# Prefix products ahead of the attention, routing inside it, and shares worked out in two halves

## The diff under test

The prefix products of all 29 tiles are made ahead of the loop, in 15 pairs, and copied by ScalarE to SBUF. GpSimd multiplies them by their share in the loop, and TensorE adds that part through an identity product in the place of the prefix product; the sum with h moves from GpSimd to VectorE. The shares are worked out for tiles 0 to 14 and then 15 to 28; the loop begins when the first half is there, and the second half's last steps stand in the loop. Variances and roots are taken in five groups of units. Scaling goes to GpSimd for units 0 to 23, inside the loop from turn 7 on, with transposes and logits one and two turns later. The gate steps of the first group are in the loop; of the second group two steps are in the loop, eight behind it, eight in the first round of the expert products. The diff, cut to its core:

```diff
+GATE_TAIL = 10
+LN_GROUPS = [(0, 4), (4, 11), (11, 18), (18, 24), (24, 29)]
+BY_POOL = 24
+PRE_PAIRS = (29 + 1) // 2
+HIGH_IT = 6
+HALVES = [(0, 15), (15, 29)]
...
+def scale_plan():
+
+    at, free = {}, 0
+    for a, b in LN_GROUPS[:-1]:
+        free = max(free, b + 3)
+        for u in range(a, b):
+            at[u] = free
+            free += 1
+    return at
+
+
+SCALE_IT = scale_plan()
+SCALED = {i: u for u, i in SCALE_IT.items()}
+TURNED = {i + 1: u for u, i in SCALE_IT.items()}
+LOGIT = {i + 2: u for u, i in SCALE_IT.items()}
+FIRST_GATE = SCALE_IT[GROUPS[0][1] - 1] + 3
+SECOND_GATE = SCALE_IT[GROUPS[1][1] - 1] + 3
+SHARES_IT = FIRST_GATE + 11
...
-    places = [(m, e) for m in range(5) for e in (1, 3, 7)]
+    places = [(0, 5), (0, 6), (0, 7)] + [(m, e) for m in range(1, 5) for e in (1, 3, 7)]
...
+            def prefix_sums(n):
+
+                if n >= 3:
+                    pe.wait_ge(s["f_pre"], n - 2)
+                for j in range(2 * n, min(2 * n + 2, TT)):
+                    at = (1 + SPLIT.index(j) if j in SPLIT else 0) * TP
+                    mm = pe.matmul(ps[0:TP, n % 3, j % 2 * 256:j % 2 * 256 + 256], tab("prefix", TP + 1)[:, at:at + TP],
+                                   unit(vals[0:TP + 1, :], j), start=True, stop=True)
+                mm.then_inc(s["f_pps"], 1)
+
+            pe.wait_ge(s["d_carry"], 16)
+            for n in range(PRE_PAIRS):
+                prefix_sums(n)
             pe.wait_ge(s["f_vsb"], 2)
             pe.wait_ge(s["g_lo"], 2)
-            pe.wait_ge(s["d_carry"], 16)
+            pe.wait_ge(s["f_pre"], PRE_PAIRS)
...
+            def transposes(u):
+
+                if u < BY_POOL:
+                    pe.wait_ge(s["g_xn"], u + 1)
+                else:
+                    pe.wait_ge(s["g_xv"], u - BY_POOL + 1)
+                if u >= 2:
+                    pe.wait_ge(s["g_t"], u - 1)
+                for n in range(2):
+                    mm = pe.transpose(ps[:, 2 + u % 2, n * TP:(n + 1) * TP], xn[u % XB][:, n * 128:(n + 1) * 128],
+                                      ident[0:TP, 0:TP])
+                mm.then_inc(s["g_tps"], 1)
+
+            def logits(u):
+
+                pe.wait_ge(s["g_t"], u + 1)
+                n = sum(u >= a for a, _ in GROUPS) - 1
+                bank, at = 6 + n % 2, (u - GROUPS[n][0]) * 32
+                if u == GROUPS[2][0]:
+                    pe.wait_ge(s["g_logit"], 1)
+                for n in range(2):
+                    mm = pe.matmul(ps[0:TP, bank, at + n * 2 * E:at + (n + 1) * 2 * E],
+                                   all_t[:, u * TU + n * TP:u * TU + (n + 1) * TP], gw_c, start=True, stop=True)
+                mm.then_inc(s["g_ps"], 1)
...
                 if live(i):
                     wait(pe, "y_h", i - 1)
-                    v = unit(vals[0:TP + 1, :], i)
-                    at = (1 + SPLIT.index(i) if i in SPLIT else 0) * TP
-                    pe.matmul(ps[0:TP, 2 + p, 0:256], tab("prefix", TP + 1)[:, at:at + TP], v, start=True, stop=True)
                     wait(pe, "y_dwt", i + 1)
                     pe.matmul(ps[0:TP, 4 + p, 0:256], dwT[p], vseg, start=True, stop=False)
-                    wait(pe, "y_self2", i + 1)
+                    wait(pe, "y_near", i + 1)
+                    pe.matmul(ps[0:TP, 4 + p, 0:256], ident[0:TP, 0:TP], near_part[p], start=False, stop=False)
+                    wait(pe, "y_self", i + 1)
                     pe.matmul(ps[0:TP, 4 + p, 0:256], ident[0:TP, 0:TP], self_part[p], start=False, stop=True).then_inc(s["y_ps"], 1)
+                if i in LOGIT:
+                    logits(LOGIT[i])
+                if i in TURNED:
+                    if i == SHARES_IT + 1:
+                        pe.wait_ge(s["g_cwt"], 1)
+                    transposes(TURNED[i])
+                if i == SHARES_IT:
+                    turn_weights(0, 2 + (TURNED[i] + 1) % 2)
 
             pipeline(pe, attend, TT, 2, 2)
-
-
-            def transposes(u):
-
-                pe.wait_ge(s["g_xn"], u + 1)
-                bank = 7 - u % 2 * 4
-                if u >= 2:
-                    pe.wait_ge(s["g_t"], u - 1)
-                for n in range(2):
-                    mm = pe.transpose(ps[:, bank, n * TP:(n + 1) * TP], xn[u % XB][:, n * 128:(n + 1) * 128],
-                                      ident[0:TP, 0:TP])
-                mm.then_inc(s["g_tps"], 1)
-
-            def logits(u):
-
-                pe.wait_ge(s["g_t"], u + 1)
-                bank, at = (4, u * 32) if u < 4 else (5, (u - 4) * 32) if u < 16 else (6, (u - 16) * 32)
-                for n in range(2):
-                    mm = pe.matmul(ps[0:TP, bank, at + n * 2 * E:at + (n + 1) * 2 * E],
-                                   all_t[:, u * TU + n * TP:u * TU + (n + 1) * TP], gw_c, start=True, stop=True)
-                mm.then_inc(s["g_ps"], 1)
-
-            def turn_weights(n):
-
-                pe.wait_ge(s["g_cw"], n + 1)
-                for i, g in enumerate(CWB[n]):
-                    w = min(QT, NT - QT * g) * E
-                    mm = pe.transpose(ps[0:w, 7 if n else 2, i * TP:(i + 1) * TP], cw[:, g * QT * E:g * QT * E + w], ident[0:TP, 0:TP])
-                mm.then_inc(s["g_cwps"], 1)
+            ahead = max(u for i, u in TURNED.items() if i < TT + 2) + 1
+            for u in range(ahead, NU):
+                logits(u - 1)
+                transposes(u)
+            logits(NU - 1)
...
-            pe.wait_ge(s["y_h"], TT)
-            transposes(0)
-            transposes(1)
-            for u in range(NU):
-                logits(u)
-                if u + 2 < NU:
-                    transposes(u + 2)
-                if u == 13:
-                    turn_weights(0)
             pe.wait_ge(s["g_cwt"], 1)
             for k in range(0, E * NM + LAG, 2):
                 m, e = k // E, k % E
                 if m < NM:
                     up_product(m, e)
                     up_product(m, e + 1)
-                if k == 0:
...
+            for n in range(2):
+                keep_sums(n)
+            share_std(0)
+            for n in range(2, 5):
+                keep_sums(n)
+            share_exp(0)
+            for n in range(5, 8):
+                keep_sums(n)
+            share_std(1)
+            share_high(0)
+            for n in range(8, PRE_PAIRS):
+                keep_sums(n)
 
             act.wait_ge(s["f_dw"], 1)
+
+            def copy_x(u):
+
+                act.wait_ge(s["g_tps"], u + 1)
+                act.activation(all_t[:, u * TU:(u + 1) * TU], ps[:, 2 + u % 2, 0:TU], ACT.Copy).then_inc(s["g_t"], 1)
+
+            def tile_root(k):
+
...
+                if i == 0:
+                    share_exp(1)
+                if i == HIGH_IT:
+                    share_high(1)
                 if live(i + 2):
+                    if i + 2 == HALVES[1][0]:
+                        act.wait_ge(s["f_dw"], 2)
                     wait(act, "y_dps", i + 1)
                     act.activation(grid(dwr[p], 64), dhl[:, bass.ds((i + 2) * 64, 64)].unsqueeze(1)
                                    .to_broadcast([TP, 2, 64]), ACT.Copy).then_inc(s["y_dwr"], 1)
-
+                if i in TURNED:
+                    copy_x(TURNED[i])
+                if i == SHARES_IT:
+                    weights_turned(0, 2 + (TURNED[i] + 1) % 2)
+                for k, (_, end) in enumerate(LN_GROUPS):
+                    if i == end + 1:
+                        tile_root(k)
+                if i == FIRST_GATE + 1:
+                    gate_exp(0)
+
+            act.wait_ge(s["d_ebias"], 32)
             pipeline(act, attend, TT, 2, 2)
-
-            act.wait_ge(s["ln2"], 5)
-            act.activation(rstd, vare, ACT.Sqrt).then_inc(s["ln2_root"], 1)
-
-            def copy_x(u):
-
-                act.wait_ge(s["g_tps"], u + 1)
-                bank = 7 - u % 2 * 4
-                act.activation(all_t[:, u * TU:(u + 1) * TU], ps[:, bank, 0:TU], ACT.Copy).then_inc(s["g_t"], 1)
-
-            def gate_exp(n):
-
-                act.wait_ge(s["g_exp"], 2 * n + 1)
-                lo, hi = (u * UT * E for u in GROUPS[n])
-                act.activation(prob[:, lo:hi], pick[:, lo:hi], ACT.Exp).then_inc(s["g_exp"], 1)
-
-            def weights_turned(n):
...
+            def scale(u):
+
+                pool.wait_ge(s["ln2"], 10 * sum(u >= a for a, _ in LN_GROUPS))
+                if u >= XB:
+                    pool.wait_ge(s["g_tps"], u - XB + 1)
+                pool.tensor_tensor(grid(xn[u % XB], C), unit(h[0:TP, :], u), spread(rstd[:, u * UT:(u + 1) * UT], C), ALU.mult)\
+                    .then_inc(s["g_xn"], 1)
+
             def attend(i, p, live):
                 if live(i):
+                    if i == HALVES[1][0]:
+                        pool.wait_ge(s["f_dw"], 2)
                     wait(pool, "y_ps", i - 1)
+                    wait(pool, "f_pre", i // 2 + 1)
+                    pool.tensor_tensor(grid(near_part[p], C), grid(pre_sum[:, i * B * C:(i + 1) * B * C], C),
```

(227 more changed lines are left out.)

109 lines of the change are left out of this document (25 added, 84 removed).

## The program it belongs to

```python
B, C = 4, 64                      # 3136 image rows + 77 text rows per image, 3213 in all
h = concat([conv_tokens(x), txt]) # unfold 3x3, relu(t W1 + b1), sigmoid(h1 W2 + b2) * t, W3 + b3
h = h + attention(layernorm(h))   # Haar coefficients for far scores, variance-scaled softmax, W_O
h = h + experts(layernorm(h))
# attention: causal; each row's share of every Haar segment, of the rows of its own segment before it,
# and of itself; y = sum of shares * values
# experts: logits = x gate_w + gate_b; softmax over 8; the two largest kept as weights;
#          sum over e of weight_e * (gelu(x W1_e + b1_e) W2_e + b2_e)
```

## Baseline

| what | before |
|---|---|
| median of 3 runs | 609.31 us |
| profiled execution, its own time | 608.17 us |
| its span | 606.4 us |
| granted TensorE clock, mean | 0.917 |
| PE busy | 537.3 us (89%) |
| DVE busy | 459.6 us (76%) |
| ACT busy | 342.1 us (56%) |
| POOL busy | 56.4 us (9%) |

### One profiled run, no edit

The page is one execution under the profiler, slowest core; times in us unless marked ns, Lnnn a source line. Parts: engine busy times, 40 slices in busy tenths (PEclk is TensorE's granted clock), DMA queues, the critical chain, the costliest instruction groups (busy, mean ns, idle before and its releaser), DMA issues.

```text
span 606.4 us, 9402 instructions
## 1 busy us (share of the span) xinstructions
PE 537.3 (89%) x3276; PEld 302.8 (50%) x3276; DVE 459.6 (76%) x1145; ACT 342.1 (56%) x770; POOL 56.4 (9%) x98
## 2 busy tenths in 40 slices
PE   4999999999999966888259957889999999999997
PEld 1455555555455542335136647854555554555554
DVE  2666777758988889976669966878888777777774
ACT  1544444457777774971223323357676777666674
POOL 0000000000000000451049910000000000000000
PEclk9999999999999987888569975559999999999999
DMA  8432522222220001100010000607877788677772
GB/s 206 117 98 84 190 72 72 71 72 72 72 67 6 1 2 33 58 0 6 0 37 1 1 0 2 247 23 274 301 295 273 282 318 297 270 270 291 299 248 84
DMA packets 30594, 77.46 MB, mean 128 GB/s; under 512 B 18371, under 2 KB 22272, under 8 KB 26816
## 3 DMA queue, kind: packets, MB, share of 16 engines
q1 hardware_dynamic: 28899, 75.42, 35.9%
q10 hardware_dynamic: 1648, 1.45, 1.0%
HBM read 73.12 MB, written 3.74 MB: 127 GB/s over the span
## 4 chain that ended last, share of the span: by engine, by line
PE 69%; DVE 16%; POOL 6%; ACT 3%; issue 2%; SPq 1%; DMA 1%; POOLq 0%; DVEq 0%; ACTq 0%
PE ps L992 16%; PE ps L981 14%; PE ps L668 8%; PE ps L713 8%; PE ps L702 6%; POOL work L1318 3%; POOL work L1315 3%; PE ps L742 2%; DVE stack_f L1516 2%; PE ps L959 2%; PE ps L1011 2%; PE ps L866 1%; PE ps L1004 1%; PE ps L950 1%; DVE work L1386 1%
## 5 line engine op out<-in xcount | busy, mean ns | idle before, releaser
L1257 ACT ACTIVATE vx<-ps,bias 128x448 f32<-128x448 f32 (+1 forms) x240 | 129.9, 623 | 58.9 <-PE ps L981 58.9
L1883 DVE TENSOR_TENSOR vx<-vx 128x448 f32<-128x448 f32 (+1 forms) x240 | 131.8, 605 | 39.6 <-ACT vx L1257 35.2
L992 PE MATMUL ps<-vx 128*64 128x448 f32 (+1 forms) x480 | 101.4, 543 | 0.2
L981 PE MATMUL ps<-stack,wts 64*128 64x448 f32 (+1 forms) x720 | 99.1, 382 | 1.9 <-ACT vx L1257 1.9
L1061 ACT ACTIVATE work<-ps,bias 128x448 f32<-128x448 f32 x140 | 78.2, 638 | 37.9 <-PE ps L702 37.9
L1386 DVE TENSOR_TENSOR work<-work,vx 128x448 f32<-128x448 f32 x140 | 79.9, 614 | 18.6 <-ACT work L1061 18.6
L981 PEld LDWEIGHTS ps<-stack,wts 64*128 64x128 f32 x720 | 69.9, 188 | 37.9 <-ACT vx L1257 22.5
L668 PE MATMUL ps<-vx,wts_f 128*64 128x448 f32 x280 | 59.6, 562 | 7.6 <-DMA vx<-in_pair_dram 7.6
L713 PE MATMUL ps<-work,w_sb 128*64 128x448 f32 x280 | 58.8, 549 | 0.0
L992 PEld LDWEIGHTS ps<-vx 128*64 128x64 f32 x480 | 29.2, 137 | 45.8 <-issue 42.4
L702 PE MATMUL ps<-vxr,workr 64*128 64x448 f32 x210 | 46.4, 388 | 0.0
(11 more groups left out here) (243 smaller groups left out, 805.3 us busy)
## 6 DMA issues: line engine op xcount, KB each, us to landing
vx<-cw_rows SPq DMA_DIRECT2D x28, 1792.0 KB, 6.6
vx<-in_pair_dram SPq DMA_DIRECT2D x27, 291.0 KB, 3.2
vx<-in_pair_dram SPq DMA_DIRECT2D x54, 116.0 KB, 3.5
out_dram<-h SPq DMA_DIRECT2D x28, 112.0 KB
vx<-cw_rows SPq DMA_DIRECT2D x2, 896.0 KB, 4.5
work<-in_table_dram SPq DMA_DIRECT2D x1, 1780.0 KB, 9.3
work<-in_table_dram SPq DMA_DIRECT2D x1, 839.0 KB, 5.0
cw_rows<-stack_f SPq DMA_DIRECT2D x7, 56.0 KB, 1.6
```

The costliest lines, as they stand in the source:

```text
L981: mm = pe.matmul(ps[:, e % 2 * 2 + side, 0:n], w[rows, e * HID:(e + 1) * HID], x[m % 2][rows, 0:n], start=(step == 0), stop=(step == 2))
L992: mm = pe.matmul(ps[side * C:(side + 1) * C, 4 + m % 2, 0:units_of(m) * TU], ew2_sb[:, e * C:(e + 1) * C], act_of(m, e, side), start=(e == ...
L1257: act.activation(act_of(m, e, side), ps[:, e % 2 * 2 + side, 0:units_of(m) * TU], ACT.Gelu, bias=eb1_sb[:, e:e + 1])\
L1883: dve.tensor_tensor(g3d, g3d, shares[:, :, side, e % 4], ALU.mult).then_inc(s["e_gm"], 1)
```

## Expected

The prediction took the kernel to be bound by chains where the change acts, not by TensorE's peak. From 609 us, 22 us were gained before the expert products and 3 given back, rounded up to 592 us, range 580 to 603.

## On the chip

Slower: a run takes 1.5% more time than it did.

The changed kernel takes 618.16 us in the median of four runs (615.82 to 620.57), the kernel before 609.59 us beside it. The ratio is 1.015, with a 95% interval of 1.0097 to 1.0203: slower by about 1.5%. The forecast was 592 us.

A forecast was written before the change was run, and what follows sets the result against it.

The forecast's parts named there:

- The loop was forecast at 58 us: Attention loop: GpSimd's 50 us, VectorE's 37 plus about 18, engine coupling and table loads give 58 us in place of 38.
- the 2.0 us that I allowed a turn: Attention loop: the pace per tile behind the forecast of 58 us for 29 tiles.
- TensorE should stay at full clock across the join: From loop to expert products: full clock where 390 to 400 us had half clock, counted as 0 to 3 us.
- The part behind the loop was forecast at 14 us in place of 51: Between loop and expert products: few scalings, logits and gate steps left, so the products' steady part starts near 380 us.
- The loop may start 4 us earlier, at 308 us: Attention loop's start: it may begin after half of the shares, about 4 us earlier, from about 308 us.
- The gate steps moved into the first expert round cost about 3 us: First expert round: eight steps of the second group, with VectorE nearly full there, give back about 3 us.
- The strongest way to the other side: Attention loop: engines take turns in each tile, 2.7 us per tile, 78 us in all, ending at 612 us; slower had 0.04.
- The forecast's sum of 590: Whole kernel: 609 - 22 + 3, rounded up to 592 us for waits not seen.

## Looking back

### Why the prediction was wrong

**The main cause.** The change moves the routing into the attention loop, and with it rounds of variances and roots whose results are handed from VectorE over ScalarE and VectorE to GpSimd within three turns. At those rounds TensorE stands idle for 1.3 to 2.4 us at a time; behind them its granted clock fell from 1.0 to 0.5, and at 0.5 a turn with routing needs 3.15 us of TensorE, at 1.0 it takes 1.63 us. The loop took 77 us at a mean clock of 0.69. With 27 products whose results nobody reads put into the idle stretches, and every wait and every order left as it was, the clock stayed at 1.00, the loop took 60 us, and the kernel went from 618.2 to 603.1 us. The second cause is the order behind the loop: the next unit's transposes are issued behind the last unit's logits, one unit at a time at 1.82 us. Issued ahead of them, the kernel took 609.5 us; with both mended 597.8 us.

Point by point:

- *The loop was forecast at 58 us, from VectorE's 55 and GpSimd's 50 us of work.* The step that failed is that TensorE had no term in it. Its work per turn was never added up for a half clock, at which the routing of the kernel before already ran. Two identity products of 0.85 us, 0.59 for the logits, 0.45 for the transposes and 0.40 for the tile's own two steps make 3.1 us, above the 2.0 us that I allowed a turn. The two engines' work itself was somewhat less than forecast, 48.7 us on VectorE and 47.4 on GpSimd; with the clock held the loop took 60 us, so near the 58 in part because more waiting made up for less work.
- *"TensorE should stay at full clock across the join".* No reason was given; in the even loop of the kernel before the clock was at 1.00 from 316 to 354 us, and in its routing at 0.50. It failed in the loop itself, three times: near 314, 328 and 365 us. Each time TensorE had waited just before, for a copy of ScalarE behind a table load (1.28 us each) or for GpSimd's part behind the roots. The fall near 314 us comes from the shares of the second half, whose table load stands in the loop, and not from the routing.
- *The part behind the loop was forecast at 14 us in place of 51.* It took 27, from 386 us to 413.2 us, where the expert products' steady part begins (402.6 us before). Twelve units' logits in single file at half clock, from 386.7 to 408.0 us, are 21 us of it; at the pace of the kernel before, 1.04 us per unit, they would be 12.5. With two units under way the stretch from the loop's end to the last logits went from 22 to 15 us.
- *The loop may start 4 us earlier, at 308 us.* It started where forecast: GpSimd's first product for the loop began at 308.56 us and TensorE's first transposition in the loop at 309.75 us. But this is not 4 us earlier. In the kernel before, the same two began at 309.73 and 310.14 us; the 312.6 us that the forecast took for the loop's start is its first tile's last product (312.63 us). The first tile's sum was in h about 2 us earlier, at 312.35 in place of 314.40 us. The gain was 0.4 to 2 us.
- *The gate steps moved into the first expert round cost about 3 us.* It was 1.7 us: from the Gelu table load to the end 208.1 us in place of 206.4.
- *The strongest way to the other side was named as turns of 2.7 us, 78 us in all, and 612 us.* The length was nearly right (77 us), its reason was not. The engines' waits on each other were still there with the clock held, 10.0 us of GpSimd's for the roots, and the loop took 60 us all the same. The 612 us lie within 1% of the kernel before, to which the forecast gave 9%; it gave 4% to what came, a slower kernel. That is little when TensorE's clock had been at 0.5 for nearly 50 us beside this very work, as the forecast itself said of the routing.

Put together: the loop ended 20 us later than forecast (386 in place of 366 us), and the part behind it took 13 us more. The forecast's sum of 590 had been rounded up by 2, and the gate steps cost 1.3 us less. That leaves some 30 us, and the profiled execution (620.6 us) is 28.6 us above 592. By the medians the miss is 26 us, of which the held clock and the better order together gave back 20.4. Where the remaining 5.8 us lie was not measured; with both mended the stretch from the loop's end to the Gelu table load still took 17.7 us, at a mean granted clock of 0.63, and no run took the half clock away there.

**What makes the clock stay down is not shown.** In the changed kernel TensorE was busy without a gap from 328 to 347 us and the clock did not rise; it rose at about 351 us. In another kernel, with the same code in the loop and another order only behind it, it fell near 325 us and was back before 332 us, then fell near 342 us and stayed low for some 40 us. With the 27 products moved to other turns (609.5 us) the clock fell behind three idle stretches and was soon back each time, once before the next added product had begun (334.7 against 335.3 us). An idle stretch does not always cost the clock either: 2.25 us of it left the clock at 1.00 once. So what is shown is that with the idle stretches filled no fall came in the loop (the whole kernel's mean clock was 0.945 to 0.954 in all four executions, in the changed kernel's four 0.907 to 0.919); when a fall comes and how long it lasts is open. The Trainium skill, TensorE: Matmul & The Clock Gate, section "Part 1: The HAM clock gate (the "warmup" mystery)", says that the array's clock is halved by default and that activity releases it. The trace agrees on the fall behind idle stretches. On the way up the measurement differs from a plain reading of it: being busy in the profile's sense, 4.00 of 4.00 us from 336 to 340 us at a granted clock of 0.50, did not release it.

### What to carry to other kernels

When work is moved into a loop that was even, look at the rounds that come once in a few turns and not at the mean load: here one hand-over through three engines made the matrix engine wait 1.3 to 2.4 us, and where that cost it the clock, the next turns paid for 20 us and more. Add up TensorE's work per turn at half clock as well as at full clock; where the half-clock sum is above the other engines' pace, an idle stretch is not a loss of its own length but a change of what bounds the loop. A loop that is cut short by moving its work elsewhere must keep its software pipelining in what is left behind it. And products that nobody reads, put where the matrix engine stands idle, are a cheap way to tell a loss by waiting from a loss by the clock.

### What was not expected of the hardware

- 27 idle matrix products made the kernel 15.1 us faster; the same 27 in other turns made it 8.7 us faster. At full clock two passes of 256 columns take about 0.43 us, so they are some 12 us of added work (27 x 0.43).
- The clock did not rise in 19 us in which TensorE was busy throughout (328 to 347 us), and with the same loop in another execution it was back some 7 us after its fall.
- Two half-clock stretches of about the same work cost very differently: in the routing of the kernel before half clock cost little to each unit (1.04 us with two units under way), while behind the loop of the changed kernel it added to a chain of three links (1.82 us).
